# Linear attention in a four-layer network: both rounds written out and interleaved, layernorms ahead, output bias moved to VectorE

**Trace summary.** One profiled execution on the slowest core, in us unless ns is written; L12 is line 12 of the kernel. 1 busy time (PEld: TensorE's weight loads), 2 busy tenths in 40 slices (PEclk: granted clock), 3 DMA queues, 4 the chain that ended last, 5 costly groups with the idle time before them and its releaser, 6 DMA issues. The chain is left out here.

```text
span 2232.0 us, 29962 instructions
## 1 busy us (share of the span) xinstructions
PE 1662.2 (74%) x9515; PEld 1042.0 (47%) x9515; DVE 1278.7 (57%) x2857; ACT 918.1 (41%) x2009; POOL 289.7 (13%) x332
## 2 busy tenths in 40 slices
PE   4884899995883884578844487784567598999967
PEld 3883688874881542244533355463334121222224
DVE  5334545555333555445577676686755686878813
ACT  1661344431661333223211155361122276878862
POOL 3332000003332000000000000000002021222120
PEclk9996999995896997579966798897777598999988
DMA  8320000000320000000000000000000312220000
GB/s 328 98 59 16 1 1 1 1 1 12 100 57 18 0 0 0 0 1 0 0 0 0 0 1 1 0 0 0 0 0 28 99 37 72 53 52 7 2 1 19
DMA packets 47110, 59.76 MB, mean 27 GB/s; under 512 B 4688, under 2 KB 41616, under 8 KB 44688
## 3 DMA queue, kind: packets, MB, share of 16 engines
q1 hardware_dynamic: 42896, 49.87, 7.6%
q0 software_dynamic: 4096, 8.40, 1.3%
HBM read 34.33 MB, written 17.63 MB: 23 GB/s over the span
## 5 line engine op out<-in xcount | busy, mean ns | idle before, releaser
L2545 DVE TENSOR_REDUCE scratch<-psum 128x1 f32<-128x1024 f32 x256 | 300.5, 1219 | 86.0 <-PE psum L2368 86.0
L2505 ACT ACTIVATE scratch<-psum 128x512 f32<-128x512 f32 x512 | 273.0, 599 | 68.1 <-PE psum L2396 67.2
L141 POOL TENSOR_TENSOR ln_rstd<-ln_var_eps,minus_half 128x4 f32<-128x4 f32 x48 | 50.1, 1044 | 1065.0 <-DVE ln_var_eps L132 968.8
L2396 PE MATMUL psum<-w_moe,scratch 75*128 75x512 bf16 x512 | 165.0, 395 | 12.9 <-DMA w_moe<-dense_max 9.1
L159 PE MATMUL psum<-w_const,normed 128*128 128x128 f32 x136 | 30.8, 368 | 191.0 <-DVE normed L1464 99.6
L2409 PE MATMUL psum<-scratch 128*32 128x512 f32 x1024 | 139.9, 619 | 0.7 <-ACT scratch L2505 0.7
L2396 PEld LDWEIGHTS psum<-w_moe,scratch 75*128 75x128 bf16 x512 | 39.9, 98 | 186.4 <-ACT scratch L2505 128.1
L420 ACT ACTIVATE scratch<-psum,w_moe 128x128 f32<-128x128 f32 x368 | 105.5, 369 | 41.9 <-PE psum L347 41.7
L159 PEld LDWEIGHTS psum<-w_const,normed 128*128 128x128 f32 x136 | 20.9, 186 | 203.7 <-DVE normed L1464 95.5
L169 ACT ACTIVATE normed_T<-psum 128x512 f32<-128x512 f32 x32 | 19.1, 596 | 229.6 <-PE psum L159 229.6
L2367 PE MATMUL psum<-scratch,w_moe 64*128 64x512 bf16 x256 | 91.9, 413 | 24.9 <-DVE scratch L2545 13.0
(11 more groups left out here) (347 smaller groups left out, 3603.9 us busy)
## 6 DMA issues: line engine op xcount, KB each, us to landing
moe_out<-scratch SPq DMA_DIRECT2D x8, 512.0 KB, 3.8
dense_parts<-scratch SPq DMA_DIRECT2D x8, 384.0 KB, 3.6
w_moe<-dense_parts SPq DMA_DIRECT2D x16, 192.0 KB
scratch<-dense_parts SPq DMA_DIRECT2D x16, 192.0 KB
moe_slots<-residual SPq DMA_DIRECT2D x2, 1472.0 KB, 15.2
w_window<-in_window SPq DMA_DIRECT2D x1, 2372.5 KB, 14.6
w_routed<-in_routed SPq DMA_DIRECT2D x1, 2248.0 KB, 18.9
w_moe<-in_moe SPq DMA_DIRECT2D x1, 2133.0 KB, 9.3
```

The source lines that it names most:

```text
L2396: nc.tensor.matmul(K.bank[4 + e % 3], K.e_key[rows, n, h, kt * P:(kt + 1) * P], K.e_query[rows, n, h, half * CHUNK:(half + 1) * CHUNK], st ...
L2505: nc.scalar.activation(K.e_prob[:, g % 2, h, :], K.bank[4 + (QUAD * g + h) % 3], ACT.Exp, scale=E_D ** -0.5)\
L2545: nc.vector.tensor_reduce(K.e_max[:, w % 2, column:column + 1], K.psum[:, 2 * (at % 2) * CHUNK:2 * (at % 2 + 1) * CHUNK], AXX, ALU.max, ne ...
```

**Timings so far.**

- median of 3 runs: 2228.6 us (2228.57 to 2230.88)
- the profiled execution: 2233.79 us, span 2232.0 us
- granted TensorE clock, mean: 0.849
- TensorE matmul busy: 1662.2 us (74%)
- VectorE busy: 1278.7 us (57%)
- ScalarE busy: 918.1 us (41%)
- GpSimd busy: 289.7 us (13%)

**Computes.**

```python
def _L1_attn_ref(x, beta, Wq, bq, Wk, bk, Wv, bv, Wo, bo):
    ...
    s, b, d = x.shape                      # (2, 1024, 128)
    h, dh = (N_HEADS, D_HEAD)              # 16 heads of 8
    def proj(W, bias):
        y = x @ W.T + bias
        return y.reshape(s, b, h, dh).transpose(1, 2, 0, 3)
    q = proj(Wq, bq)
    k = proj(Wk, bk)
    v = proj(Wv, bv)
    scale = math.sqrt(dh) * jnp.exp(beta)[None, :, None, None]
    q = jax.nn.softplus(q / scale)
    k = jax.nn.softplus(k / scale)
    kv = jnp.cumsum(k[..., :, None] * v[..., None, :], axis=2)
    kn = jnp.cumsum(k, axis=2)
    num = jnp.einsum('bhsk,bhskv->bhsv', q, kv)
    den = jnp.einsum('bhsk,bhsk->bhs', q, kn)
    out = num / den[..., None]
    out = out.transpose(2, 0, 1, 3).reshape(s, b, d)
    return out @ Wo.T + bo
...
    x = x + 0.5 * _L1_ffn_ref(_layernorm(x, axis=-1), ...)      # routed
    x = x + _L1_attn_ref(_layernorm(x, axis=-1), L1_attn_beta, ...)
    x = x + 0.5 * _L1_ffn_ref(_layernorm(x, axis=-1), ...)      # routed again
```

**Modification.** The loop is gone and each of its two rounds has buffers of its own. VectorE computes the layernorms of all four chunks first, then adds the output bias (now stored on all 128 partitions) to the residual, then works through round 0 and round 1. TensorE projects round 1 before it sums round 0. ScalarE forms the features of both rounds one after the other. The two sums of the second denominator are accumulated in one PSUM bank by two matmuls, so ScalarE's copy of a sum and VectorE's addition are gone; the product over both heads' chunks is split in two, and each half of the output has its own signal. The softplus sum is written over the relu.

The removed loop bodies, are cut to their first line.

```diff
--- before.py
+++ after.py
@@ -1269,22 +1269,28 @@
 
 
 class Linear:
-    SEMS = LN_SEMS + (" act scale_raw scale_ready proj_done abs_done softplus_raw value_ready products_ready sums_done"
-                      " sum_copied heads_ready out_done out_used")
+    SEMS = ("dve scale_raw scale_ready var_ready rstd_ready normed_ready normed_T_done normed_T_ready proj_done abs_done exp_done"
+            " relu_done log_done value_ready products_ready sums_done sums_used inverted heads_ready out_done bias_added out_used")
 
     def __init__(self, K, name):
         self.K, self.S = K, semaphores(K.sem, name, self.SEMS)
 
     @staticmethod
     def buffers(K):
-        def chunks(n):
...
+        def halves(n):
+            return K.scratch(2 * n * CHUNK).rearrange("p (j i n) -> p j i n", j=2, i=n)
+        K.a_xn, K.a_xT = halves(2), halves(2)
+        K.a_abs, K.a_feat = halves(4), halves(4)
+        K.a_value, K.a_prod, K.a_inv, K.a_num = halves(2), halves(3), halves(2), halves(2)
+        K.a_stats = K.scratch(CHUNKS * CT * 6).rearrange("p (c t s) -> p c t s", c=CHUNKS, t=CT)
+        K.a_moments = K.scratch(CHUNKS * CT * 2).rearrange("p (c t s) -> p c t s", c=CHUNKS, t=CT)
+        K.a_var, K.a_rstd = (K.scratch(CHUNKS * CT).rearrange("p (c t) -> p c t", c=CHUNKS) for _ in range(2))
         K.a_scale = K.scratch(1)
         K.a_bias = K.scratch(2)
         K.a_ebeta = K.scratch(1)
@@ -1293,133 +1299,210 @@
         pass
 
     def gpsimd(self, pool):
-        loop(pool, CHUNKS + 2, lambda k: ln_rstd(self.K, self.S, pool, k))
+        K, S, nc = self.K, self.S, self.K.nc
+        for n in range(CHUNKS):
+            pool.wait_ge(S.var_ready, n + 1)
+            nc.gpsimd.tensor_tensor(K.a_rstd[:, n], K.a_var[:, n], K.half[:, :], ALU.pow).then_inc(S.rstd_ready, 1)
 
     def tensor(self, pe):
         K, S, nc = self.K, self.S, self.K.nc
-        pe.sem_inc(S.normed_used, 2)
         pe.wait_ge(K.s_load["linear"], 16)
 
-        def body(j):
+        def transpose(j):
             for i in range(2):
                 pe.wait_ge(S.normed_ready, 2 * j + i + 1)
+                if j:
+                    pe.wait_ge(S.normed_T_ready, i + 1)
                 for t in range(CT):
-                    m = nc.tensor.transpose(K.bank[i][:, t * P:(t + 1) * P], K.a_normed[i][:, t * P:(t + 1) * P], K.w.ident)
...
+                    m = nc.tensor.transpose(K.bank[i][:, t * P:(t + 1) * P], K.a_xn[:, j, i, t * P:(t + 1) * P], K.w.ident)
+                m.then_inc(S.normed_T_done, 1)
+        def project(j):
+            for n, (w, i) in enumerate(((K.w.a_q, 0), (K.w.a_k, 0), (K.w.a_q, 1), (K.w.a_k, 1), (K.w.a_v, 0), (K.w.a_v, 1))):
+                pe.wait_ge(S.normed_T_ready, 2 * j + i + 1)
+                if j and n < 4:
+                    pe.wait_ge(S.abs_done, n + 1)
+                    pe.wait_ge(S.relu_done, n + 1)
+                elif j:
+                    pe.wait_ge(S.value_ready, n - 3)
+                nc.tensor.matmul(K.bank[2 + n], w, K.a_xT[:, j, i, :], start=True, stop=True).then_inc(S.proj_done, 1)
+        def sums(j):
+            pe.wait_ge(S.normed_T_ready, 4)
+            if j:
+                pe.wait_ge(S.inverted, 2)
+                pe.wait_ge(S.sums_used, 3)
+            for n, (bank, parts) in enumerate(((0, (0,)), (1, (1, 2)), (2, (1,)), (3, (2,)))):
+                pe.wait_ge(S.products_ready, 3 * j + (1, 3, 3, 3)[n])
+                if not j and n >= 2:
+                    pe.wait_ge(S.abs_done, 4 + n - 1)
+                    pe.wait_ge(S.relu_done, 4 + n - 1)
+                for p in parts:
+                    m = nc.tensor.matmul(K.bank[bank], K.w.a_heads, K.a_prod[:, j, p, :], start=(p == parts[0]), stop=(p == parts[-1]))
+                m.then_inc(S.sums_done, 1)
+        def out(j):
             for i in range(2):
+                pe.wait_ge(S.heads_ready, 2 * j + i + 1)
+                if j:
+                    pe.wait_ge(S.out_used, i + 1)
+                else:
+                    pe.wait_ge(S.abs_done, 8)
+                    pe.wait_ge(S.relu_done, 8)
                 for t in range(CT):
-                    out = K.bank[5 + i][:, t * P:(t + 1) * P]
-                    nc.tensor.matmul(out, K.a_out[:, i, t * P:(t + 1) * P], K.w.a_o, start=True, stop=False)
-                    m = nc.tensor.matmul(out, K.w.ones[0:1, :], K.w.a_bo, start=False, stop=True)
-            m.then_inc(S.out_done, 1)
-        loop(pe, 2, body)
+                    m = nc.tensor.matmul(K.bank[4 + i][:, t * P:(t + 1) * P], K.a_num[:, j, i, t * P:(t + 1) * P], K.w.a_o, start=True, stop=True)
+                m.then_inc(S.out_done, 1)
+        transpose(0)
+        project(0)
+        transpose(1)
+        project(1)
+        sums(0)
+        out(0)
+        sums(1)
+        out(1)
 
     def scalar(self, act):
         K, S, nc = self.K, self.S, self.K.nc
-        ch = Chain(act, S.act)
         act.wait_ge(K.s_load["linear"], 16)
         nc.scalar.activation(K.a_ebeta, K.w.a_beta, ACT.Exp, scale=-1.0).then_inc(S.scale_raw, 1)
-        act.wait_ge(S.scale_ready, 1)
-        def body(j):
+        def normed_T(j):
             for i in range(2):
-                act.wait_ge(S.normed_used, 2 * j + i + 3)
-                nc.scalar.activation(K.a_xT[:, i, :], K.bank[i], ACT.Copy).then_inc(S.normed_T_ready, 1)
+                act.wait_ge(S.normed_T_done, 2 * j + i + 1)
+                nc.scalar.activation(K.a_xT[:, j, i, :], K.bank[i], ACT.Copy).then_inc(S.normed_T_ready, 1)
+        def magnitudes(j):
             for n in range(4):
                 act.wait_ge(S.proj_done, 6 * j + n + 1)
-                bias = K.a_bias[:, n // 2:n // 2 + 1]
-                ch(nc.scalar.activation(K.a_abs[:, n, :], K.bank[2 + n], ACT.Abs, scale=K.a_scale, bias=bias))
-                nc.scalar.activation(K.a_relu[:, n, :], K.bank[2 + n], ACT.Relu, scale=K.a_scale, bias=bias)
-            ch.settle()
+                nc.scalar.activation(K.a_abs[:, j, n, :], K.bank[2 + n], ACT.Abs, scale=K.a_scale, bias=K.a_bias[:, n % 2:n % 2 + 1])\
+                    .then_inc(S.abs_done, 1)
+                nc.scalar.activation(K.a_feat[:, j, n, :], K.bank[2 + n], ACT.Relu, scale=K.a_scale, bias=K.a_bias[:, n % 2:n % 2 + 1])\
+                    .then_inc(S.relu_done, 1)
+        def exponentials(j):
             for n in range(4):
-                ch(nc.scalar.activation(K.a_abs[:, n, :], K.a_abs[:, n, :], ACT.Exp, scale=-1.0))
-            ch.settle()
+                act.wait_ge(S.abs_done, 4 * j + n + 1)
+                nc.scalar.activation(K.a_abs[:, j, n, :], K.a_abs[:, j, n, :], ACT.Exp, scale=-1.0).then_inc(S.exp_done, 1)
+        def logs(j):
             for n in range(4):
-                nc.scalar.activation(K.a_log[:, n, :], K.a_abs[:, n, :], ACT.Ln, bias=1.0).then_inc(S.softplus_raw, 1)
+                act.wait_ge(S.exp_done, 4 * j + n + 1)
+                nc.scalar.activation(K.a_abs[:, j, n, :], K.a_abs[:, j, n, :], ACT.Ln, bias=1.0).then_inc(S.log_done, 1)
+        def values(j):
             for i in range(2):
                 act.wait_ge(S.proj_done, 6 * j + 5 + i)
-                nc.scalar.activation(K.a_value[:, i, :], K.bank[6 + i], ACT.Identity, bias=K.w.a_bv).then_inc(S.value_ready, 1)
-            act.wait_ge(S.sums_done, 3 * j + 2)
-            nc.scalar.activation(K.a_sum[:, 0, :], K.bank[3], ACT.Copy).then_inc(S.sum_copied, 1)
-        loop(act, 2, body, ch, 8)
+                nc.scalar.activation(K.a_value[:, j, i, :], K.bank[6 + i], ACT.Identity, bias=K.w.a_bv).then_inc(S.value_ready, 1)
+        normed_T(0)
+        act.wait_ge(S.scale_ready, 1)
+        magnitudes(0)
+        values(0)
+        exponentials(0)
+        normed_T(1)
+        logs(0)
+        magnitudes(1)
+        values(1)
+        exponentials(1)
+        logs(1)
 
     def vector(self, dve):
         K, S, nc = self.K, self.S, self.K.nc
         ch = Chain(dve, S.dve)
+        tt = nc.vector.tensor_tensor
         mul = lambda out, a, b: nc.vector.tensor_tensor(out, a, b, ALU.mult)
-        dve.sem_inc(S.out_used, 1)
+        chunk = lambda n: n // 2 + 2 * (n % 2)
+        def stats(n):
+            for t in range(CT):
+                ch(nc.vector.bn_stats(K.a_stats[:, n, t, :], K.x_tile(chunk(n), t)))
+            ch.settle()
+            for t in range(CT):
+                ch(nc.vector.bn_aggr(K.a_moments[:, n, t, :], K.a_stats[:, n, t, :]))
+            ch.settle()
+            nc.vector.tensor_scalar(K.a_var[:, n], K.a_moments[:, n, :, 1], EPS, None, ALU.add).then_inc(S.var_ready, 1)
+        def normalise(n):
+            dve.wait_ge(S.rstd_ready, n + 1)
+            for t in range(CT):
+                m = nc.vector.tensor_scalar(K.a_xn[:, n // 2, n % 2, t * P:(t + 1) * P], K.x_tile(chunk(n), t), K.a_moments[:, n, t, 0:1],
+                                            K.a_rstd[:, n, t:t + 1], ALU.subtract, ALU.mult)
+            m.then_inc(S.normed_ready, 1)
+        def softplus(j, n):
```

(72 more changed lines are left out.)

**Forecast.** A serial relay between engines, not one engine, bounds the linear-attention stage: 45 us to round one's end plus 22 us for the rest make 67 instead of 107.6, 41 less, so 2187 us, range 2180 to 2196.

**Outcome.** Run time went down by 2.2%.

The kernel takes 2180.25 us (2179.77 to 2184.56, 4 runs) against 2229.57 before: ratio 0.9783, 95% interval 0.9766 to 0.98, or 49.3 us less. The first two fences are the busy time by stretches, before and after: stretch and length in us, busy us (instructions) of TensorE's matmuls and weight loads, VectorE, ScalarE and GpSimd, granted TensorE clock, and last DMA share and GB/s. Each has the first routed stage, the linear attention and the second routed stage.

The account below looks back on a forecast made before the run.

Parts of the forecast that it names:

- A serial relay bounds the stage, no engine: Linear attention: rounds pass serially from TensorE to ScalarE to VectorE and back, 107.6 us before the change.
- Round two's front is hidden: Linear attention: round two's projections, exponentials, logarithms and layernorms are done by round one's end, 45 us after the start.
- An output half is a quarter of the 11.6 us that a round's output took, 2.9 us: Linear attention's output matmuls on TensorE: one half without bias matmuls takes 2.9 us, and its update 0.9.
- Round one waits 2 us for the second projection and 1.7 for a sum; round two 1.7 and 1 for its sums: VectorE's waits on TensorE: projection ends some 2 us after products, low-clock sum 1.7; round two 1.7, other sums about 1.
- The front takes 22 us: Linear attention, stage start to first softplus sum: about 22 us, against 22.5 before.
- The layernorms cost little ahead: VectorE at the stage's start: four layernorm statistics ahead cost little, since only two precede the first normalisation.
- The bias additions cost nothing: VectorE in linear attention: four additions of 0.69 us fall where it waits for the logarithms.
- The forecast for the other side: Second routed stage: TensorE clock rises later, some 45 us of matmuls cost twice their time, about 2,234 us; slower 0.02.

**Why the prediction was right in direction and range, and 10 us off in the stage.**

The forecast was 2187 us (2180 to 2196), by a linear-attention stage shortened from 107.6 to 67 us; measured were 2180.25 us, ratio 0.9783 (0.9766 to 0.98), and a stage of 56.8 us. The time lies inside the range by 0.25 us, and that is luck: no term of the sum was shorter than what it measured, so the misses added up instead of cancelling.

**The main cause.** VectorE's chain through the stage no longer waits for a whole step of another engine. Of the 50.9 us that the chain lost, 19.3 lay between the last head and the update (23.7 to 4.4 us), 13.9 between the last product and the first reciprocal (15.0 to 1.1), 13.1 between round one's end and round two's softplus (13.1 to 0), 2.7 in the front, 2.0 in the heads and updates. VectorE's own work hardly shrank (47.9 to 44.6 us), and the two routed stages beside it kept their length (112.9 and 154.9 us). Three parts of the change brought this, and undoing each brings waits back. With the rounds in series again the stage grew by 13.0 us. When inside each round only whole steps were handed over (all products, all sums, both heads, both outputs) it grew by 16.0. With the bias matmuls back it grew by 8.8. Moved alone, on the kernel before, the bias shortened the stage by 17.9: VectorE's waits at the two outputs, 11.85 us each, fell to 3.88 and 3.66, which is 16.2 of the 19.3. These overlap and don't add up: in the changed kernel the first half of the output hides under VectorE's second head, so a slow output costs about half as much there.

**"A serial relay bounds the stage, no engine": right.** TensorE was busy 53 of 107.6 us, VectorE 48.

**"Round two's front is hidden": right.** VectorE began round two's softplus with no wait; in series it waited 14.4 us for it.

**"An output half is a quarter of the 11.6 us that a round's output took, 2.9 us": a term mis-sized.** It took 2.1. The step counted matmuls as if each cost the same. In the kernel before a bias matmul with one row of weights followed every output matmul, and each change between one-row and 128-row weights held the weight loads up for 0.22 us: eight output and eight bias matmuls, 32 records in the profile, took 11.6 us. With the same 32 records in groups of eight of a kind they took 8.1 us, and the 16 output records alone 3.8, all at granted clock 0.50. So of the 7.8 us that the bias cost in a round, 3.5 were the alternation and 4.3 the bias records.

**"Round one waits 2 us for the second projection and 1.7 for a sum; round two 1.7 and 1 for its sums": the step that failed.** 6.4 us were forecast between products and reciprocals, 1.1 came. The forecast put each sum behind all products, though the changed kernel gives TensorE the first product early: round two's first sum began at 894.70 and VectorE passed from its last product to the reciprocal at 897.01 without a gap. In round one the early product did not help, since the first sum stood behind round two's projection all the same. There the forecast had the projection end too late and the sum too long: the projection took 7.1 us, not 8, and ended at 878.2, with VectorE's last product (878.1) and not 2 us behind it, and with the granted clock at 1.00 from 878 to 884 us, not at the low level that the forecast took, the reciprocal began 1.1 us after that product. Made to wait for all products and all sums, VectorE stood still 4.8 and 7.7 us in the two rounds.

**"The front takes 22 us": 19.8.** The term was taken over from the kernel before, where the transposes of two chunks stood apart, the granted clock was 0.68 in the stretch from 861 to 871 us and the projections took 8.5 us. With the two transposes back to back the projections began 6.4 us after the stage's start (10.2 before), the clock was 0.89 from 860 to 866 us and they took 5.9. ScalarE, which VectorE waits for there, so ended the features 13.6 us after the start (18.5 before); it then did the values and round two's copies ahead of the logarithms, about 2 us that the kernel before spent later, and 2.7 us of the lead were left.

**The layernorms cost little ahead: right, but taking them out of the rounds gives little by itself.** Moved alone, with the rounds written out, they shortened the stage by 2.3 us: VectorE then waited 5.7 and 5.4 us for the sums in their place, where it had spent 7.6 and 7.4 on them, and round two's front, with a longer projection and one more table load on ScalarE, gave 2.0 of these 4.0 us back. The 13.9 us needed both this and the early sums. The bias additions cost nothing, as forecast: 2.5 us at 864.31, and VectorE still waited 6.7 us for the logarithms.

**The forecast for the other side** had the clock of the second routed stage rise later, some 45 us of matmuls at twice their time, 2,234 us. No row gave the 45 us, and 2187 and 45 make 2232. The clock was 0.88 there, 0.89 before, in 154.9 and 154.4 us.

**What stays open.** The stages that no kernel here changes don't take the same time in each execution: the six behind the second routed stage took 1119.0 us in the profiled execution before, 1117.4 after, 1116.7 with the bias matmuls grouped, and 1110 to 1111 in the five other kernels of the experiments. The profiled executions of the kernels before and after were each 4 us slower than the median. So whole times and stages differ: rounds in series, whole hand-overs and the bias matmuls put back cost 13.0, 16.0 and 8.8 us in the stage and 6.7, 10.8 and 5.6 in the time, and the bias moved alone gave 17.9 and 23.5. The first three compare times that were not measured beside each other. As ratios to the kernel before, the intervals of the rounds in series (0.9795 to 0.9828) and of the bias matmuls put back (0.9789 to 0.9822) overlap with that of the change (0.9766 to 0.98), so for these two the stage in the trace is the evidence and not the time. No run isolates why the times differ from the stages. The clock's own share of the gain (0.61 to 0.78 in the stage) was not separated either, nor was the sum that is now accumulated in PSUM; the heads, where it falls, lost 0.7 us.

**What to carry to other kernels.**

Where a stage is a relay between engines, follow the chain of the engine that ends it and list its waits; hand over each part when it is ready, not the whole step, before looking for work to overlap: here this was worth 16.0 us of the stage, the overlap of the rounds 13.0, each undone alone in the changed kernel. When work is taken out from beneath a wait, ask what the engine will wait for instead: moving the layernorms alone gave 2.3 us where they had filled 15. A one-row bias matmul between matmuls with full weights was far dearer here than its share of the arithmetic (7.8 of the 11.6 us of a round's output); add the bias in another engine's idle time, or at least group such matmuls.

**What the runs showed of the hardware.**

Alternating one-row and 128-row weights cost 0.36 us a record (11.58 us for 32), eight of a kind in sequence 0.25, the output records alone 0.24, all at granted clock 0.50 (1.2 GHz). The Trainium skill says in "TensorE: Matmul & The Clock Gate", section "LDWEIGHTS (loading the stationary operand)", that a weight load is priced by its columns and not by its rows; this agrees, as eight one-row loads took the same 1.78 us as eight of 128 rows. The extra is the pause of 0.22 us at each change between them; whether the rows of the weights or those of the other operand, one too in a bias matmul, bring it was not separated.

In the kernel before, the granted clock stayed at 0.50 through 11.6 us of alternating matmuls, the transposes and 3.8 us of the projection, and only then rose (0.90 from 914.5 us). With the output matmuls alone, starting from the same 0.50, it was at 1.00 (2.4 GHz) six microseconds after they began. TensorE was busy throughout the output matmuls in both (11.57 of 11.58 us, 3.78 of 3.78).
